# One load of the first x block, a longer first row of unread matmuls, and the setup matmuls behind the first turns of x

**Profiler page.** One profiled execution on the slowest core, in us unless ns is written; L12 is line 12 of the kernel. 1 busy time (PEld: TensorE's weight loads), 2 busy tenths in 40 slices (PEclk: granted clock), 3 DMA queues, 4 the chain that ended last, 5 costly groups with the idle time before them and its releaser, 6 DMA issues.

```text
span 652.6 us, 16016 instructions
## 1 busy us (share of the span) xinstructions
PE 579.8 (89%) x4930; PEld 410.5 (63%) x4930; DVE 477.7 (73%) x1910; ACT 471.1 (72%) x1135; POOL 430.8 (66%) x351
## 2 busy tenths in 40 slices
PE   8899999999998889999999999999999999997000
PEld 4567666666666467777777777777777777765000
DVE  5579989999996797776666666666666666664163
ACT  4888878888875268987888888888888887876000
POOL 3112268888878667744888888888888788778100
PEclk9999999999998999999999999999999999999555
DMA  8956688999867789977988889889898888886899
GB/s 320 359 186 207 208 273 270 319 303 288 283 214 230 259 272 330 330 243 169 150 138 143 144 147 142 143 138 150 140 146 144 139 145 142 144 130 71 267 412 374
DMA packets 102086, 140.44 MB, mean 215 GB/s; under 512 B 15538, under 2 KB 87762, under 8 KB 101458
## 3 DMA queue, kind: packets, MB, share of 16 engines
q1 hardware_dynamic: 69440, 97.28, 47.0%
q0 software_dynamic: 29040, 38.68, 35.6%
q10 hardware_dynamic: 3522, 3.44, 1.6%
HBM read 79.19 MB, written 64.89 MB: 221 GB/s over the span
## 4 chain that ended last, share of the span: by engine, by line
PE 59%; DVE 20%; DMA 8%; issue 5%; SPq 3%; ACT 3%; POOL 1%; ACTq 0%; POOLq 0%; DVEq 0%
PE psD L1384 14%; PE psQ L1353 13%; PE psK L1353 12%; PE psT L1324 6%; DMA acc_scratch<-arena 4%; SPq L529 3%; DVE stats L856 3%; DMA W<-acc_scratch 2%; PE psT L1375 2%; PE psD L1445 2%; PE psV L1375 2%; DVE W L958 2%; DVE W L970 1%; DVE arena L984 1%; PE psQ L1409 1%
## 5 line engine op out<-in xcount | busy, mean ns | idle before, releaser
L642 POOL DMA_INDIRECT acc_scratch<-arena x159 | 250.3, 1574 | 69.6 <-ACT arena L697 36.8
L596 POOL DMA_INDIRECT xlist_scratch<-list_row,dest x128 | 135.5, 1059 | 39.9 <-issue 35.4
L1384 PE MATMUL psD<-W,arena 128*128 (+1 forms) x955 | 135.5, 273 | 0.0
L1162 DVE COPY arena<-psT 128x512 f16<-128x512 f16 x191 | 81.1, 425 | 66.8 <-PE psT L1324 65.3
L1353 PE MATMUL psK<-W,arena 128*128 (+1 forms) x576 | 109.3, 326 | 2.3 <-DVE arena L1162 2.3
L1353 PE MATMUL psQ<-W,arena 128*128 (+1 forms) x570 | 108.2, 326 | 0.1
L1384 PEld LDWEIGHTS psD<-W,arena 128*128 128x128 f16 x955 | 85.4, 98 | 6.8 <-ACT arena L685 0.3
L688 ACT ACTIVATE arena<-arena 128x192 f16<-128x192 f32 x191 | 69.2, 362 | 12.4 <-DVE arena L1184 0.6
L697 ACT ACTIVATE arena<-psD,arena 128x256 f32<-128x256 f32 x159 | 73.1, 460 | 4.7 <-DMA acc_scratch<-arena 4.3
L1324 PEld LDWEIGHTS psT<-ident,arena 128*128 128x128 f16 x764 | 58.1, 98 | 25.4 <-issue 1.5
L1324 PE MATMUL psT<-ident,arena 128*128 128x128 f16 x764 | 73.8, 219 | 0.0
(11 more groups left out here) (188 smaller groups left out, 1082.3 us busy)
## 6 DMA issues: line engine op xcount, KB each, us to landing
arena<-xlist_scratch SPq DMA_DIRECT2D x159, 136.0 KB
arena<-in_w_early_dram SPq DMA_DIRECT2D x24, 640.0 KB, 5.0
W<-acc_scratch SPq DMA_DIRECT2D x24, 512.0 KB, 12.6
acc_scratch<-arena SPq DMA_DIRECT2D x16, 512.0 KB, 8.8
arena<-in_L_attn_x_dram SPq DMA_DIRECT2D x9, 512.0 KB, 7.7
xlist_scratch<-pad_scratch SPq DMA_DIRECT2D x32, 136.0 KB
list_row<-xrow_scratch SPq DMA_DIRECT2D x32, 136.0 KB, 4.3
acc_scratch<-arena SPq DMA_DIRECT2D x33, 128.0 KB, 4.2
```

The source lines that it names most:

```text
L596: nc.gpsimd.indirect_dma_start(xlist[:, :], bass.IndirectOffsetOnAxis(ap=dest[:, n:n + 1], axis=0), list_row[j % LISTS][:, :], None).then_ ...
L642: nc.gpsimd.indirect_dma_start(acc[t % ACCS][:, :], bass.IndirectOffsetOnAxis(ap=token[:, (t - NT) % DEEP:(t - NT) % DEEP + 1], axis=0), y ...
L1162: nc.vector.tensor_copy(xT[t % 2].rearrange("p s c t -> p (s c t)"), psX[t % 2]).then_inc(xT_done, 1)
L1384: last = nc.tensor.matmul(psY[u], aT[u][0:height, part], weights(t - 2, GUW + q * H, H, height), start=(n == 0), stop=(n == len(parts) - 1))
```

**Starting point.**

| what | value |
|---|---|
| median of 3 runs | 655.28 us (653.89 to 656.11) |
| the profiled execution's own time | 654.74 us |
| its span | 652.6 us |
| TensorE busy | 579.8 us (89%) |
| VectorE busy | 477.7 us (73%) |
| ScalarE busy | 471.1 us (72%) |
| GpSimd busy | 430.8 us (66%) |
| chain that ended last, by engine | PE 59%, DVE 20%, DMA 8%, issue 5% |

**Computes.**

```python
x = L0_attn_x                                   # [8, 512, 256]
def _layernorm(x, eps=1e-05):
    m = jnp.mean(x, axis=-1, keepdims=True); v = jnp.var(x, axis=-1, keepdims=True)
    return (x - m) / jnp.sqrt(v + eps)
qkv = _layernorm(x) @ w_qkv
q, k, v = heads(qkv);  q = elu(q) + 1;  k = elu(k) + 1
decay = sigmoid(decay_param)                    # one per head
running_kv, running_ksum = scan(k * v, decay), scan(k, decay)
out = q * running_kv / clip(sum(q * running_ksum), 1e-6)
x = x + out @ w_out
x = x + moe(_layernorm(x))                      # logits = xf @ router_w.T + router_b; top 4 of 32
```

**Modification.** The first x block is loaded by one transfer of 512 KB instead of two of 256 KB, and VectorE waits for all of it ahead of its first statistics. The row of 13 unread matmuls and the row of 8 become one row of 26 ahead of the first turns, written to another PSUM bank. The setup matmuls move behind the first turns of x and the matmuls that subtract its high half, in front of the first keys.

```diff
-        first_x_loaded = [sem(f"first_x_loaded{h}") for h in range(2)]
+        first_x_loaded = sem("first_x_loaded")
...
-            for h in range(2):
-                sp.dma_start(x_sb[0][:, 2 * h:2 * h + 2], xv[0][:, 2 * h:2 * h + 2]).then_inc(first_x_loaded[h], 16)
+            sp.dma_start(x_sb[0], xv[0]).then_inc(first_x_loaded, 16)
...
                 for j in range(TS):
-                    if n == 0 and b == 0 and j % 2 == 0:
-                        dve.wait_ge(first_x_loaded[j // 2], 16)
                     nc.vector.bn_stats(stats[n][:, j], src[:, j]).then_inc(ln_stats[n], 1)
...
             dve.wait_ge(ln_words_made, 1)
+            dve.wait_ge(first_x_loaded, 16)
             norm_stats(0, x_sb[0], 0)
...
-            pe.wait_ge(warm_made, 1)
-            warm_up(13, psK[:, :])
-            pe.wait_ge(consts_made, 5)
-            pe.wait_ge(consts_loaded, 48)
-            for c in range(HC):
-                nc.tensor.matmul(psT[0][:, c:c + 1], headsel[:, c * P:(c + 1) * P], decay_in[:, :], start=True, stop=True)
-            nc.tensor.matmul(psT[1][:, 0:P], headsel[:, 0:P], headsel[:, 0:P], start=True, stop=True)
-            nc.tensor.matmul(psV[:, 0:E], ones_row, rb_row, start=True, stop=True)
-            for c in range(HC):
-                last = nc.tensor.transpose(psD[:, 0, c * E:(c + 1) * E], rw_nat[:, c * P:(c + 1) * P], ident32[0:E, 0:E])
-            last.then_inc(setup_mm, 1)
+            def setup():
+
+                pe.wait_ge(consts_made, 5)
+                pe.wait_ge(consts_loaded, 48)
+                (the same matmuls and transposes)
+                last.then_inc(setup_mm, 1)
...
-            warm_up(8, psQ[:, :])
+            pe.wait_ge(warm_made, 1)
+            warm_up(26, psV[:, :])
+            pe.wait_ge(consts_made, 3)
             for c in range(HC):
                 xn_in(0, c)
             xn_minus_high(0)
+            setup()
             pe.wait_ge(wqkv_lo, 1)
             keys(0, 0)
             steps(step)
```

More of the change, by code:

```diff
@@ L1230, in warm_up @@
                     nc.tensor.matmul(bank, picks[:, 0:P], picks[:, :], start=True, stop=True)
-            pe.wait_ge(warm_made, 1)
-            warm_up(13, psK[:, :])
-            pe.wait_ge(consts_made, 5)
-            pe.wait_ge(consts_loaded, 48)
-            for c in range(HC):
-                nc.tensor.matmul(psT[0][:, c:c + 1], headsel[:, c * P:(c + 1) * P], decay_in[:, :], start=True, stop=True)
-            nc.tensor.matmul(psT[1][:, 0:P], headsel[:, 0:P], headsel[:, 0:P], start=True, stop=True)
-            nc.tensor.matmul(psV[:, 0:E], ones_row, rb_row, start=True, stop=True)
-            for c in range(HC):
-                last = nc.tensor.transpose(psD[:, 0, c * E:(c + 1) * E], rw_nat[:, c * P:(c + 1) * P], ident32[0:E, 0:E])
-            last.then_inc(setup_mm, 1)
+            def setup():
+                pe.wait_ge(consts_made, 5)
+                pe.wait_ge(consts_loaded, 48)
+                for c in range(HC):
+                    nc.tensor.matmul(psT[0][:, c:c + 1], headsel[:, c * P:(c + 1) * P], decay_in[:, :], start=True, stop=True)
+                nc.tensor.matmul(psT[1][:, 0:P], headsel[:, 0:P], headsel[:, 0:P], start=True, stop=True)
+                nc.tensor.matmul(psV[:, 0:E], ones_row, rb_row, start=True, stop=True)
+                for c in range(HC):
+                    last = nc.tensor.transpose(psD[:, 0, c * E:(c + 1) * E], rw_nat[:, c * P:(c + 1) * P], ident32[0:E, 0:E])
+                last.then_inc(setup_mm, 1)
             def xn_in(b, c):
```

**After the run.** The edit cost 0.51% of the run time.

Compared side by side with the kernel before on one chip, 34 executions each, the changed kernel took 659.83 us (median; 654.37 to 666.26) and the kernel before 656.00 us (652.44 to 663.91). The ratio is 1.0051, with a 95% interval of 1.0031 to 1.0071. On 656 us that is 3.3 us longer (2.0 to 4.7). The measured 659.83 us lies above the predicted range, which ended at 658.2. The executions of one kernel lie up to 11.5 and 11.9 us apart, far more than the three runs before showed (653.89 to 656.11).

What follows compares the result with a forecast made beforehand. The prediction took the chain from the first load of x through statistics and turns to the first keys as the bound. 0.4 us for the load plus 0.7 for the setup made 1.1 us slower: 656.1 us, range 654.2 to 658.2.

Steps and rivals of the forecast that it cites:

- the load of x: At the first statistics: one transfer makes them wait for all of x, 0 to 0.9 us later, taken as 0.4 us.
- the moved setup: Between the last subtracting matmul and the first keys: 1.13 us of setup, about 0.4 hidden, keys about 0.7 us later.
- the longer unread row: Ahead of the first turns: 26 unread matmuls end near 9.0 us, cost nothing if the clock rises when it did.
- delays of the first keys reach the end whole: From the first keys on: TensorE, ScalarE and VectorE have little slack, so a delay reaches the end nearly whole.
- The prediction's own way to a slower end: Before the turns: TensorE's clock rises late or falls, turns over 2 us later, about 658.5 us; slower by over 0.3%: 0.15.
- within 0.3%: Whole kernel: time within 0.3% of the kernel before, chance 0.77; faster by more 0.08, slower by more 0.15.

**Why the prediction was wrong.**

The prediction added 0.4 us for the load of x and 0.7 us for the moved setup to 1.1 us, and put the longer unread row at nothing. It forecast 656.1 us, 0.8 above the 655.28 of the three runs it had, and at most 658.2; measured were 659.83, by the ratio 3.3 us longer.

**That delays of the first keys reach the end whole** held as far as the traces can follow them: the first keys start 1.76 us later, the third batch's statistics 1.77 us later, and the statistics near 190 us, with one stretch at half clock behind each kernel, 1.61 us later. Here are eight kernels with the shift (how much later the third batch's statistics start in the trace) and the time by the ratio with its interval, in us:

| kernel | shift | time |
|---|---|---|
| the change | 1.77 | 3.3 (2.0 to 4.7) |
| one transfer of x alone | 1.06 | -0.1 (-2.4 to 2.2) |
| longer row and moved setup alone | 0.70 | 0.0 (-2.1 to 2.1) |
| the change with 21 unread matmuls | 2.00 | 2.8 (0.9 to 4.5) |
| one transfer, 5 unread matmuls ahead of the keys | 1.70 | 1.6 (-0.5 to 3.7) |
| 30 unread matmuls ahead of the keys | 6.63 | 3.9 (1.7 to 6.1) |
| the change with its setup twice | 3.18 | 6.0 (3.7 to 8.1) |
| the change with its setup four times | 9.87 | 10.5 (8.0 to 13.1) |

Time less shift is 0.1 us in the mean of the eight, but between -2.7 and 2.8 in the single ones. Three intervals don't hold their own shift: the change and its setup run twice took longer, the 30 unread matmuls less. So the times agree with a delay that arrives whole on average, and don't prove it for each kernel.

**The step that failed is the load of x, which was mis-sized.** The prediction took 0.4 us for waiting on all of x in one transfer, from bounds of 0 to 0.9. It measured 1.02 us: the first statistics start at 4.86 us in place of 3.84, and in all six traces with one transfer they start between 4.86 and 5.25, in the three with two halves between 3.79 and 3.94. The bounds assumed that one transfer has all of x no later than two halves had it. It has it later: from 2.5 to 3.0 us the transfers moved 299 GB/s before and 90 GB/s after, and over those nine traces 293 to 326 GB/s with two halves and 41 to 90 with one transfer. The Trainium skill's page "DMA: Bandwidth & Descriptors" (Anatomy of one DMA — SWDGE (gpsimd) path, two cost components) fits a transfer issued from GpSimd by about 2.0 us and its bytes at 436 GB/s. By that fit, 256 KB more are an estimated 0.6 us. This load is issued from SyncE, and its trace has 1.02, so here the measurement decides. The load of the key weights, issued half a microsecond earlier, runs beside it; how much of the 1.02 us each of the two makes wasn't tested.

**The setup matmuls were sized right.** The prediction had 1.13 us of work with 0.4 hidden, 0.7 late. With the two half loads put back and TensorE's part of the change left in, the keys start 0.70 us later (12.65 against 11.95 us).

**The unread row was misread and harmless.** The prediction had it end near 9.0 us. It ended at 10.2, because its matmuls came every 0.43 us until 7.45 us, not until 4.9 as before; the turns wait for ScalarE and start at 10.46 all the same. With 21 unread matmuls in place of 26 the row ended 2.27 us ahead of the turns, and the kernel was still 2.8 us slower than the one before (0.9 to 4.5).

**The main cause** of the slower time that the runs show is thus the later start of the first keys: 1.02 us by the load of x, and the rest of 1.76 by setup matmuls that used to fill time in which TensorE waited for x. That is about half of the 3.3 us measured. In the prediction's terms the sum of 1.1 us should have been 1.8. That alone would have left the forecast inside its own range; what carried the result out of it has no term in the prediction and stays open.

**The other 1.5 us stay open** (0.2 to 2.9 by the interval). Neither half of the change shows them: one transfer of x alone took 0.1 us less than the kernel before, the longer row and the moved setup alone as long as it, each within 2.2 us. The rival that came nearest is TensorE's clock: with the setup matmuls run four times at their new place it fell to 1.2 GHz from about 14 to 24.5 us, and the time rose by 10.5 us, where the path alone gives 5.2; with the setup twice the time was 6.0 us longer with a shift of 3.18; with the same delay made of wide unread matmuls instead, 1.6 us. This points to the setup in front of the keys. Against it, no trace with one copy or two shows the fall there, and the count of executions with a low mean clock doesn't follow the setup: 11 of 36 in the change, 1 of 6 with its setup twice, 4 of 12 with the unread matmuls in its place, 0 of 12 with the longer row and the moved setup alone. The clock may carry a small part of the difference. Executions of the kernel before with a mean clock lower by 0.001 are about 0.5 us longer, and the change has 0.9559 in the mean where the kernel before has 0.9566, which makes an estimated 0.3 us. That difference in the mean is no larger than chance can make it over 32 executions, and where the rest comes from, no run shows.

The kernel before is no fixed point either. In one trace with its old order up to the first keys, the router's weights came late and the turns began 0.75 us later. An execution delayed like that loses as much as the moved setup costs (0.70), so where it happens the path is less than 1.76 us longer and the part that stays open is larger. The prediction's own way to a slower end, a clock that rises late and a row that pushes the turns back, was half seen: the clock rose 2.5 us later than in the trace before, and the row pushed nothing.

**The chances were too sure.** 0.77 for "within 0.3%" rested on three runs that lay 2.2 us apart. 34 runs of the same kernel lie 11.5 us apart. And 0.3% is 2 us, which the forecast reaches with an error of 0.7 us in the sum and a part of 1.5 us that no term covers.

**What to carry to other kernels.**

Work that fills a wait is free only where the wait is: the same 1.13 us of setup cost nothing ahead of the turns of x and 0.70 us behind them. When transfers that a first step waits for are merged, count the time until the last byte of the merged one, and not until the last byte of the parts: here the merged load let the statistics start 1.02 us later, and splitting it further, in four, ended them later than two halves did as well (5.95 against 5.25 us, in one trace). And keep matmuls of few rows in short stretches: four copies of the setup in a row made the kernel 10.5 us longer, where their length gives 5.2, and the clock was at half speed for about 10 us.

**What the runs showed that was not expected.**

- TensorE's clock can fall while the engine's row says busy. During four copies of 32-bit matmuls of 1 to 32 rows the busy time was 2.00 of 2.00 us and the granted clock went from 1.00 to 0.59 and then 0.50, for about 10 us. The kernel before has the same in its own course: from 80 to 82 us it was busy for 2.00 of 2.00 us at a granted clock of 0.52.
- In the first microseconds the granted clock reads 1.00 while matmuls of 512 columns come every 0.43 us; later they come every 0.21 us, and the step came at 4.9 us in the profiled execution before and at 7.45 us in that of the change. The weight loads of the row show it, not the clock column. The Trainium skill's page "TensorE: Matmul & The Clock Gate" (Part 1, Wait — 56ns, not 53.3ns?) has 426.7 ns from start to start at 1.2 GHz and 215.7 ns at 2.4 GHz for matmuls of 512 columns; the traces agree with 0.43 us, and with 0.22 us in the row of 30 (6.47 us).
- Setup ahead of the turns has a risk of its own: with 30 unread matmuls ahead of the keys, and the order before them unchanged, the router's weights came late, the setup started at 7.27 instead of 6.12 us, and the turns at 10.11 instead of 9.36. In both traces with one transfer of x and the old order the setup came as late (7.35 and 7.39 us), and the later x hid it (turns at 10.44 and 10.51). With the setup behind the turns, where it starts at 12.58 us, weights that are there by 7.4 us would hold up nothing.
